# GpSimd's roots moved to other units, the order of some loads changed, small weights loaded as rows and turned on VectorE

## What was changed

The inverse roots of the final norm move from units 13 and 15 to 28 and 31, with their consumer from 23 to 36; the root of the next rows' norm moves from unit 17 to 11, its sums from 13 to 9 and its consumer from 20 to 14. The operands of the last head are loaded in the following period, behind that period's next rows and the rows for the output; the residual's four loads move from the start of the stage to the first attention period, behind its next rows. The small weights (`aff`, `fgt`, `fcb`), which were loaded column by column, come as rows into `turned` and `gth`, and VectorE transposes them in `stage_ssm`. The number of transfers counted by `weights` goes from 117 to 89.

```diff
@@ -125,8 +125,9 @@
         self.fcb = sb("w_fcb", [P, 2, P])
         self.gwt = sb("w_gwt", [NH * HD, NE, NE])
         self.gth = sb("w_gth", [P, 2, P])
-        self.fgt = sb("w_fgt", [P, 2, NH])
-        self.aff = sb("w_aff", [P, 5])
+        self.turned = sb("w_turned", [P, VW])
+        self.aff = sb("w_aff", [P, VW])
+        self.fgt = self.aff[:, 5:5 + 2 * NH]
         self.gb = sb("w_gb", [P, HE])
         self.gbd = sb("w_gbd", [P, NH, NE - 1])
         self.fgw = sb("w_fgw", [P, NH, D])
@@ -289,14 +290,17 @@
                     sp.dma_start(w.fgw[:].rearrange("p n d -> p (n d)"), rows(t["L0_ffn_fgate_w"].rearrange("n d -> (n d)"), P)).then_inc(weights, 16)
                     for i, n in enumerate(("fnorm_g", "fnorm_b")):
                         sp.dma_start(w.vec[:, i, :], rows(t["L0_ffn_" + n], P)).then_inc(weights, 16)
+                    for i, n in enumerate(("ln_g", "ln_b", "fc1_b", "fc2_b", "fnorm_g")):
+                        v_ = t["L0_ffn_" + n]
+                        for m in range(4):
+                            sp.dma_start(w.turned[VW * m + i:VW * m + i + 1, :].rearrange("p (u d) -> p u d", u=2), bass.AP(v_.tensor, v_.offset, [[0, 1], [0, 2], [1, HD]])).then_inc(weights, 16)
+                    for m in range(4):
+                        for h in range(2):
+                            sp.dma_start(w.turned[VW * m + 5 + NH * h:VW * m + 5 + NH * h + NH, :], t["L0_ffn_fgate_w"][:, VW * h:VW * h + VW]).then_inc(weights, 16)
                     for m in range(P // HD):
                         r = slice(HD * m, HD * m + HD)
-                        for i, n in enumerate(("ln_g", "ln_b", "fc1_b", "fc2_b", "fnorm_g")):
-                            sp.dma_start(w.aff[r, i:i + 1], t["L0_ffn_" + n].rearrange("(d o) -> d o", o=1), allow_slow_non_contiguous=True).then_inc(weights, 16)
                         for i in range(2):
-                            sp.dma_start(w.fcb[r, i, r], t[f"L0_ffn_fc{i + 1}_w"].rearrange("o d -> d o"), allow_slow_non_contiguous=True).then_inc(weights, 16)
-                            o = 2 * HD * i + m % 2 * HD
-                            sp.dma_start(w.fgt[r, i, :], t["L0_ffn_fgate_w"][:, o:o + HD].rearrange("k d -> d k"), allow_slow_non_contiguous=True).then_inc(weights, 16)
+                            sp.dma_start(w.gth[r, i, r], t[f"L0_ffn_fc{i + 1}_w"]).then_inc(weights, 16)
 
                 def gate_weights():
                     for n in range(NH):
@@ -361,7 +365,7 @@
                 sp.dma_start(krev_d, kr).then_inc(kr_stored, 16)
                 sp.wait_ge(kr_stored, 16)
                 sp.wait_ge(s_text, 16 * 12)
-                sp.wait_ge(weights, 16 * 117)
+                sp.wait_ge(weights, 16 * 89)
 
             @block.tensor
             def _(pe):
@@ -617,7 +621,8 @@
                 one = ch.step
                 red, op, ts, cp, stt = nc.vector.tensor_reduce, nc.vector.tensor_tensor, nc.vector.tensor_scalar, nc.vector.tensor_copy, nc.vector.scalar_tensor_tensor
                 nc.vector.memset(w.wbd[:], 0.0).then_inc(w_zero, 1)
-                nc.vector.memset(w.fcb[:], 0.0).then_inc(w_zero, 1)
+                nc.vector.memset(w.gth[:], 0.0).then_inc(w_zero, 1)
+                ch.done(nc.vector.memset(w.turned[:], 0.0))
                 nc.vector.memset(w.wvn[:], 0.0).then_inc(w_zero, 1)
                 ch.done(nc.vector.memset(wblk[:], 0.0))
 
@@ -929,7 +934,7 @@
                         mm = pe.matmul(pst[:, g % 2, s, 0:NG], yc[:, D - 1 - (4 * g + s), :, :].rearrange("p s c -> p (s c)"), foldm[:], start=True, stop=True)
                     mm.then_inc(turned, 1)
                 pe.wait_ge(prepared, 1)
-                pe.matmul(psf[:, 1, 0:2 * NH], w.cen[:], w.fgt[:].rearrange("p h k -> p (h k)"), start=True, stop=True).then_inc(wt, 1)
+                pe.matmul(psf[:, 1, 0:2 * NH], w.cen[:], w.fgt, start=True, stop=True).then_inc(wt, 1)
                 pe.wait_ge(wb_ok, 1)
                 pe.wait_ge(psw_out, 3)
                 pe.wait_ge(y1_ok, 16)
@@ -1024,11 +1029,13 @@
                 red, tt, ts, cp = nc.vector.tensor_reduce, nc.vector.tensor_tensor, nc.vector.tensor_scalar, nc.vector.tensor_copy
                 ch.done(nc.vector.memset(w.blkqb[:], 0.0))
                 ch.done(nc.vector.memset(w.blkkb[:], 0.0))
-                ch.done(nc.vector.memset(w.gth[:], 0.0))
                 ch.step(nc.vector.memset(ub[:], 0.0))
                 tt(w.wmix[:, HD:].rearrange("p (e k) -> p e k", e=NE), w.gwt[:, :, 1:NE], bcast(w.gwt[:, :, 0], NE - 1), ALU.subtract).then_inc(mix_ok, 1)
                 gb4 = w.gb[:].rearrange("p (n e) -> p n e", e=NE)
                 ch.done(tt(w.gbd[:], gb4[:, :, 1:NE], bcast(gb4[:, :, 0], NE - 1), ALU.subtract))
+                ch.done(nc.vector.transpose(w.aff[:], w.turned[:]))
+                ch.step(nc.vector.transpose(w.fcb[:].rearrange("p i q -> p (i q)"), w.gth[:].rearrange("p i q -> p (i q)")))
+                ch.done(nc.vector.memset(w.gth[:], 0.0))
                 v.wait_ge(wv_done, 1)
                 tt(w.wvx[:], bmid(psf[0:D, 2, 0:VC], NH), bcast(w.blkk[:].rearrange("p (n e) -> p n e", e=NE)[:, :, 0], VC), ALU.mult).then_inc(mix_ok, 1)
                 v.wait_ge(wv_done, 2)
@@ -1049,7 +1056,7 @@
                 cp(wb[:], psw[:, 0:D]).then_inc(psw_out, 1)
                 ch.done(cp(w.blkqb[:, :, 0:HE], w.blkq[:]))
                 ch.done(cp(w.blkkb[:, :, 0:HE], bmid(w.blkk[:], 3)))
-                ts(w.fgt[:], w.fgt[:], w.aff[:, 4:5], None, ALU.mult).then_inc(prepared, 1)
+                ts(w.fgt, w.fgt, w.aff[:, 4:5], None, ALU.mult).then_inc(prepared, 1)
                 ch.step(tt(w.fgw[:].rearrange("p k (n d) -> p (k n) d", d=HD), w.fgw[:].rearrange("p k (n d) -> p (k n) d", d=HD), bmid(w.vec[:, 1, :], NH * NH), ALU.mult))
                 ch.done(red(w.cgate[:], w.fgw[:], AX.X, ALU.add))
                 v.wait_ge(wt, 2)
@@ -1789,7 +1796,7 @@
         LOGITS, GEXP, MIX = (59, 5), (62, 8), ((63, 65, 67, 69), (8, 9, 10, 11))
         PUT = (47, 60, 83, 5)
         CHECK, BOUND = 25, 51
-        FXNORM, XNORM, LASTNORM = (11, (13, 15), 23), (13, (17,), 20), (71, (74, 76), 80)
+        FXNORM, XNORM, LASTNORM = (11, (28, 31), 36), (9, (11,), 14), (71, (74, 76), 80)
         GATEEXP, FINISH = 82, 86
         assert done_at(1, 2) < LOGITS[0] and done_at(3, 2) - SPAN < LOGITS[1] < done_at(0, 0)
 
@@ -1833,8 +1840,18 @@
             def _(sp):
                 for s_, c in ((xn_ok, 1), (exped, 2), (summed, PB), (free, 1), (acc_free, 2), (stored, 16), (spilled, 16), (result, 1)):
                     sp.sem_inc(s_, c)
-                for n in range(4):
-                    sp.dma_start(h4[:, NA * n:NA * (n + 1), :], xsrc(n)).then_inc(r_load, 16)
+
+                def copies(c, n):
+
+                    qk, mt_ = qk_d[c], mt_d[c]
+                    for i, (qp, kp) in enumerate(zip(TERMS_Q, TERMS_K)):
+                        r = slice(HD * i, HD * i + HD)
+                        sp.dma_start(qop[r, n], qk[qp, D * n:D * n + D].rearrange("(e o) q -> o e q", o=HD)).then_inc(placed[n], 16)
+                        sp.dma_start(kop[r, n], qk[kp, 2 * P + HD * n:2 * P + HD * n + HD]).then_inc(placed[n], 16)
+                    if n == 0:
+                        sp.wait_ge(bound_spilled, c * 48 + 48)
+                        sp.sem_inc(sp_passed, 1)
+                    sp.dma_start(qop[KT:KT + 1, n], rows(mt_[NE * n:NE * n + NE], 1)).then_inc(placed[n], 16)
 
                 def run(p, att, pro, prev):
                     c, d = p + 1, p - 1
@@ -1843,11 +1860,20 @@
 
                         sp.wait_ge(xn_ok, c + 1)
                         sp.dma_start(hb[:], src).then_inc(h_load, 16)
+                    if not att and not prev:
+                        for n in range(4):
+                            sp.dma_start(h4[:, NA * n:NA * (n + 1), :], xsrc(n)).then_inc(r_load, 16)
                     if prev:
                         src = xsrc(d)
 
                         sp.wait_ge(result, d + 1)
                         sp.dma_start(hr[:], src).then_inc(hr_load, 16)
+                    if att:
+
+                        if not isinstance(p, int) or p > 0:
+                            sp.wait_ge(scored, p * NUB)
+                            sp.sem_inc(sp_passed, 1)
+                        copies(p, NH - 1)
                     if pro:
 
                         qk, mt_ = qk_d[c], mt_d[c]
@@ -1864,19 +1890,12 @@
                             sp.dma_start(mt_[:, x * FB:(x + 1) * FB], mt[VW * x:VW * x + HE, :]).then_inc(bound_spilled, 16)
                         sp.wait_ge(spilled, c * 48 + 64)
                         sp.sem_inc(sp_passed, 1)
-                        for n in range(NH):
+                        for n in range(NH - 1):
                             if att:
 
                                 sp.wait_ge(scored, p * NUB + (n + 1) * NU)
                                 sp.sem_inc(sp_passed, 1)
```

(13 more changed lines are left out.)

## What the kernel has to compute

```python
def _L0_ffn_ref(x, hl_w, hl_b, wq, wk, wv, gate_w, gate_b, ...):   # x: (8, 1101, 64), 4 heads, 4 experts, 16 wide
    sx = einsum('bsh,ndh->bnsd', x, hl_w) + hl_b
    q = einsum('bnsd,neod->bneso', sx, wq)
    k = einsum('bnsd,nod->bnso', sx, wk)
    v = einsum('bnsd,nod->bnso', sx, wv)
    att = softmax(einsum('bnesd,bntd->bnest', q, k) * d ** 0.5 + causal)
    qkv = einsum('bnest,bntd->bnesd', att, v)
    gs = softmax(einsum('bnsf,nef->bnse', out, gate_w) + gate_b)      # out: qkv with the experts side by side
    mixed = einsum('bnsed,bnse->bnsd', out.reshape(b, nh, s, ne, d), gs)
    resid = sx[arange(nh), arange(nh)]                                  # sequences 0 to 3 only
    fx = layernorm(mixed + resid, ln_g, ln_b)  as (b, s, nh, d)
    hx = relu(fx @ fc1_w.T + fc1_b);  hx = hx @ fc2_w.T + fc2_b         # zeros of fx stay zero
    hx = layernorm(hx + fx, fnorm_g, fnorm_b)
    return hx * softmax(hx @ fgate_w.T)   # one gate for each head

h = concat([tok(x, W), txt(x_txt, ...)], axis=1)
h = h + attn(layernorm(h), ...)           # a long convolution along the sequence (SSM), gelu, dense, gelu, layernorm
h = h + ffn(layernorm(h), ...)            # the function above
```

## The kernel as it stood

| what | value |
|---|---|
| time, median of 3 runs | 1458.52 us (1451.9 to 1459.27) |
| the profiled execution: its time, its span | 1457.69 us, 1456.0 us |
| busy share: TensorE, VectorE, ScalarE, GpSimd | 77%, 55%, 52%, 30% |
| granted TensorE clock over the span | 0.872 |
| `b_stat` roots on GpSimd | 34, mean 3.218 us |
| idle time of TensorE ahead of the product with the values (L1964), ended by GpSimd's masks | 38.8 us in 21 waits |
| idle time of TensorE ahead of turning the normed rows (L1908), ended by VectorE | 58.5 us in 8 waits, the first 44.8 us |
| the four residual loads: first issue; the first `b_hb` load: issue and landing | 388.05 us; 391.16 us and 396.33 us |

### Its profile

One profiled execution on the slowest core, in us unless ns is written; L12 is line 12 of the kernel. 1 busy time (PEld: TensorE's weight loads), 2 busy tenths in 40 slices (PEclk: granted clock), 3 DMA queues, 4 the chain that ended last, 5 costly groups with the idle time before them and its releaser, 6 DMA issues.

```text
span 1456.0 us, 39257 instructions
## 1 busy us (share of the span) xinstructions
PE 1114.4 (77%) x15223; PEld 608.3 (42%) x15223; DVE 795.1 (55%) x1490; ACT 755.3 (52%) x906; POOL 432.2 (30%) x616
## 2 busy tenths in 40 slices
PE   4898338898053799889879889969978987998932
PEld 3465227675021445344334444435434433443420
DVE  3837474316655373466466457547556746652453
ACT  0231114452001475857757757856865775787830
POOL 2000041002321221423343442542443344354341
PEclk9999659995555898999999989989999999999975
DMA  8997059920407426307304612630730640450000
GB/s 153 204 250 126 5 114 191 201 53 5 101 13 125 57 64 94 49 14 133 69 2 101 89 25 68 89 56 14 143 57 14 123 77 2 103 87 16 2 17 10
DMA packets 120236, 113.50 MB, mean 78 GB/s; under 512 B 74328, under 2 KB 91495, under 8 KB 119925
## 3 DMA queue, kind: packets, MB, share of 16 engines
q1 hardware_dynamic: 116032, 110.59, 40.3%
q10 hardware_dynamic: 3733, 0.60, 0.3%
q0 software_dynamic: 320, 0.04, 0.0%
HBM read 88.07 MB, written 22.95 MB: 76 GB/s over the span
## 4 chain that ended last, share of the span: by engine, by line
PE 41%; issue 10%; ACT 8%; DVE 7%; POOL 4%; DMA 2%; SPq 2%; ACTq 0%; DVEq 0%; POOLq 0%
PE b_pso L1964 15%; PE b_pss L1928 13%; ACT b_pb L2043 8%; PE b_psm L1990 4%; POOL b_stat L2062 2%; PE b_pss L1926 2%; DMA b_hb<-h 2%; PE b_psm L1986 1%; PE b_psm L2007 1%; POOL b_pb L2081 1%; DVE b_rq L2169 1%; PE b_psm L1910 1%; DVE b_ks L2167 1%; PE b_psm L2011 1%; SPq L1875 1%
## 5 line engine op out<-in xcount | busy, mean ns | idle before, releaser
L2043 ACT ACTIVATE b_pb<-b_pss 128x1024 f32<-128x1024 f32 (+2 forms) x736 | 649.2, 939 | 357.2 <-PE b_pss L1928 249.1
L1964 PE MATMUL b_pso<-b_pb,b_vop 128*32 128x128 f32 (+4 forms) x4800 | 414.1, 421 | 38.8 <-POOL b_pb L2081 38.8
L2081 POOL TENSOR_SCALAR_AFFINE_SELECT b_pb<-b_pb 128x256 f32<-128x256 f32 (+1 forms) x544 | 248.5, 477 | 620.4 <-ACT b_pb L2043 617.0
L1928 PE MATMUL b_pss<-b_qop,b_kop 97*32 97x512 bf16 (+3 forms) x6144 | 361.9, 338 | 67.8 <-issue 47.4
L1928 PEld LDWEIGHTS b_pss<-b_qop,b_kop 97*32 97x32 bf16 x6144 | 142.8, 97 | 291.8 <-ACT b_pb L2043 154.6
L1964 PEld LDWEIGHTS b_pso<-b_pb,b_vop 128*32 128x32 f32 x4800 | 162.2, 114 | 125.2 <-POOL b_pb L2081 40.6
L2257 DVE STREAM_TRANSPOSE b_ot<-b_pso 128x512 f32<-128x512 f32 x64 | 45.9, 717 | 158.5 <-PE b_pso L1964 156.1
L2062 POOL TENSOR_TENSOR b_stat<-b_stat,b_mh 128x18 f32<-128x18 f32 x34 | 109.1, 3218 | 35.6 <-DVE b_stat L2336 18.8
L915 PE MATMUL psc<-tz,ub 128*64 128x128 f32 x1152 | 80.7, 284 | 16.8 <-ACT tz L956 8.5
L915 PEld LDWEIGHTS psc<-tz,ub 128*64 128x64 f32 x1152 | 72.5, 142 | 25.0 <-ACT tz L956 12.4
L1990 PE MATMUL b_psm<-b_xt,w_all 65*128 65x384 f32 x144 | 63.4, 562 | 19.0 <-DVE b_rq L2169 16.5
(11 more groups left out here) (391 smaller groups left out, 1334.6 us busy)
## 6 DMA issues: line engine op xcount, KB each, us to landing
b_qop<-qk_parts_b SPq DMA_DIRECT2D x192, 144.0 KB
tz<-taps SPq DMA_DIRECT2D x64, 304.0 KB, 9.6
x<-in_x SPq DMA_DIRECT2D x16, 1024.0 KB, 13.8
qk_parts_b<-b_qs SPq DMA_DIRECT2D x16, 864.0 KB, 5.2
b_kop<-qk_parts_b SPq DMA_DIRECT2D x192, 36.0 KB
qk_parts_b<-b_ks SPq DMA_DIRECT2D x8, 432.0 KB, 4.0
n_late<-id_d SPq DMA_DIRECT2D x1, 2400.0 KB, 9.5
h<-z SPq DMA_DIRECT2D x8, 288.0 KB, 3.2
```

Source lines behind the costliest of these rows:

```text
L1928: mm = pe.matmul(pss[VW * g:VW * g + VW, u % 2, b, col:col + w], lhs, qop[:, n, e, q0:q0 + w], start=True, stop=True, skip_group_check=True)
L1964: mm = pe.matmul(acc, vop[0:P if j < NA - 1 else LAST, j, n, :], rhs, start=(j == 0), stop=(q0 == P * j if x < 2 else j == NA - 1), skip_g ...
L2043: nc.scalar.activation(pb[:, SLOT[un], 0:nb, 0:w], pss[:, s % 2, 0:nb, 0:w], ACT.Exp, scale=float(HD) ** 0.5).then_inc(exped, 1)
L2081: ins = pool.affine_select(out=v_, in_=v_, compare_op=ALU.is_ge, fill=0.0, base=0, pattern=pat, channel_multiplier=-1)
```

## Forecast, written ahead of the run

TensorE, ScalarE and GpSimd in lockstep bound the attention stage, SyncE's issuing the front. Gains and losses 13 + 4 + 28 - 1 - 16 = 28 us gave 1430 us, range 1414 to 1446.

## Measured

The edit saved 3.8% of the run time.

The kernel after takes 1397.39 us (median of 4 runs, 1394.79 to 1405.53) against 1457.99 us before: ratio of the runs 0.9621, 95% interval 0.958 to 0.9663; by the two medians it is 60.6 us less.

The account below looks back on a forecast made before the run.

Parts of the forecast that it names:

- The front: Before the attention stage, SyncE's issuing sets the end; 28 fewer transfers ahead land the text rows 13 us sooner, all counting.
- the turns on VectorE: In the front, the two transposes of the small weights on VectorE were to cost about 1 us.
- The first rows of the attention stage: At the start of the attention stage, the first rows no longer queue behind four other loads: 4 us gained.
- The first period: In the first attention period, late residual loads delay unit 13's masks: about 22 us, less the old 6, 16 us lost.
- their 6 us: In the first period, the next rows come about 6 us sooner with one head of operands fewer ahead.
- The chain: In the first period: residual loads taken about 488 us, some 10 us sums, 6.4 us roots, unit 13's masks near 508.
- the old 6: In the first period before the change, TensorE waits 6.2 us for the next rows; taken off the 22 us loss.
- The full periods: Moving roots out of masked units gains 4 us in each of six full periods and the seventh, 28 us.
- the old waits: In a full period, TensorE waits 2.3 and 2.5 us for masks delayed by 3.2 us roots.
- a small remainder: In full periods, the root at unit 11 still waits for VectorE, delaying the next mask by 1 to 2 us.

## Review

### Why the prediction was right in sign and wrong in size

The main cause of the gain is the move of the final norm's two long roots on GpSimd. They stood at units 13 and 15, whose causal masks GpSimd also makes; each takes about 3.2 us, the masks behind it came late, and TensorE waited 2.31 and 2.46 us for them in a full period and did part of its matmuls there at the lower clock. With those two roots alone moved to units 28 and 31 the kernel took 1403.71 us against 1453.41. There are two smaller gains, the small weights as rows (alone 1446.84 us) and the order of the loads (alone 1445.00 us), both against 1457.58, and one loss: the short root of the next rows' norm, moved in the same change, costs time at its new place.

- **The front: right.** 28 fewer transfers at 0.47 us each were to bring the text rows 13 us sooner, less 1 us for the turns on VectorE. VectorE took the rows 11.7 us sooner, its wait fell from 20.3 to 7.7 us, and this part alone gained 10.7 us. SyncE issued the small weights in 22.4 us for 35.4, the 13 us of the forecast. The 11.7 us are of two traces: four kernels with the old loads have the text rows issued at 169.3 to 171.7 us and four with the new at 160.1 to 163.3, 8.8 us sooner by their means, as the issue of the small weights begins 4.1 us later in the latter by their means; why is not known. The two transposes take 0.19 and 0.39 us.
- **The first rows of the attention stage: right.** Forecast 4 us from no longer queuing behind the residual's loads, 5.2 us in the traces.
- **The first period: the step that failed most.** The forecast lost 16 us there, because it took the residual's four loads to be issued in the first attention period, ahead of VectorE's wait at unit 1. The condition in the diff is `not att and not prev`: they are issued in the pass before, at 374.17 us, 69 us ahead of the first exponential, and VectorE doesn't wait for them. Units 13 to 22 of that period got 2.5 us shorter. The earlier rows did bring their 6 us, with the order of the loads alone (23.6 to 17.6 us), and the short root at unit 11 took most of them back. That is 18.5 us between forecast and trace, the larger part of the miss of 32.6 us. The chain was right and its price somewhat high: with the loads really put into the first period the kernel took 1414.54 us, 17 us above the change, where the forecast had 22 us before it took off the old 6, and units 13 to 22 took 11.9 us more than before the change, where it had 16; the masks began 40.6 us after the period's first exponential (488.51 less 447.89) where the forecast had about 44 (508 less 463.70).
- **The full periods: mechanism right, size too small.** The forecast was 4 us for each of seven periods, 28 us: the old waits, less 1 to 2 us that the short root, now at unit 11, would still cost. Over units 13 to 22 of the seven periods TensorE's idle time, the length of each stretch less its busy time, fell by 27.1 us, so the waits were sized well, in part by luck: 2.3 and 2.5 us less 1 to 2 us make 2.8 to 3.8 us, and the 4.0 us of the first full period (6.18 to 2.18 us) are reached because a third wait went too, 1.41 us for the normed rows, which the forecast didn't name. Of the 2.18 us that stay, 1.82 us are the wait behind the short root. But units 13 to 22 became 37.9 us shorter in the seven periods together. The other 10.8 us are time in the same matmuls, and that is the step that failed here: the sum put TensorE's clock at nothing. In the first full period before the change the granted clock over the stretch was 0.82, and sixteen matmuls took 1.94 us; after it the clock is 1.00 and they take 1.07 us, and the same 190 matmuls are busy for 10.10 us instead of 12.20. More of this kind was left over, as in three of the six full periods after the change the clock still dips to 0.87 or 0.88. The page "TensorE: Matmul & The Clock Gate" of the Trainium skill says in Part 1 that "the default state is throttled, and activity releases the throttle"; the trace of this period agrees, with 0.82 over the stretch with 6.3 us of idle time and 1.00 over the one with 2.3 us.
- **The range.** Its middle held 16 us of a loss that the code doesn't have. Without that term the same sum gives 44 us, 1414 us, the range's lower end; the clock's share, 10.8 us, takes it below.

What the forecast saw as a small remainder is a loss within the change: moving the short root from unit 17 to unit 11 costs. With its norm back at the old units and the final norm's sums behind it, at unit 14 for 11, the kernel with everything else changed took 1383.14 us, 14 us below the change. In the first period after the change GpSimd waits 9.72 us at that root, and TensorE 8.67 us for the masks behind it; with the root back at 17 units 13 to 22 of that period take 16.7 us instead of 21.2. GpSimd takes its instructions strictly in order: the masks of unit 13 stand behind a wait for VectorE's sums, which come in a full period only after part of the last period's mixing, and in the first only when the rows have landed. The specification table of the page "TensorE: Matmul & The Clock Gate" of the Trainium skill calls the queue of GpSimd a strict FIFO; the trace agrees, since in the first period the masks start at 469.75 us, as the root ahead of them, held back until 465.76 us, ends.

The rows of the kernel after for that first period, from the timeline, one row of VectorE and then GpSimd and TensorE:

```profile
465.59 2.55 DVE L2305 TENSOR_TENSOR b_h<-b_h,b_stat 128x2304 f32<-128x2304 f32 x1
...
465.76 4.03 POOL L2081 TENSOR_TENSOR b_statx<-b_statx,b_mh 128x9 f32<-128x9 f32 x1 [9.72 <-DVE b_statx L2219]
469.75 3.44 POOL L2100 TENSOR_SCALAR_AFFINE_SELECT b_pb<-b_pb 128x256 f32<-128x256 f32 x8
...
471.18 1.94 PE L1983 MATMUL b_pso<-b_pb,b_vop 128*32 128x512 f32 x8 [8.67 <-POOL b_pb L2100]
```

Two things stay open. One profile's stages ahead of the first period differ by about 5 us between kernels that are alike there (the first exponential comes at 463.70 us in the kernel before and at 458.97 us with only the roots moved), so single stage starts are no better than that. And the size of what the short root's old place gives is known roughly only: 14 us by the medians, which were taken beside different runs of the kernel before; 11.1 us in units 13 to 22 of the traces; but 6.8 us between the two traces' whole spans, so that other units are longer there by some 4 us, for a reason that stays open.

### What to carry to other kernels

When an engine serves masks and small odd jobs in one order, look for two things at each job's place: whether the units behind it need the engine at once, and whether the job's own input is there by then; a 1.8 us root among masks with its sums ready cost less than the same root at a free unit that waited for them. A wait that recurs in a lockstep loop is worth more than its length where the granted clock of its stretch is below 1: price it by the busy time of the same matmuls in an undisturbed stretch, 10.1 for 12.2 us in one period here. Such a gain need not come in every period: with the same waits of about 2 us the clock still dipped in three periods of six. And read the condition around a moved load to the pass in which it holds before pricing its wait: that was the largest error here, 16 us of forecast loss for a stall that the kernel doesn't have.

### What the runs showed of the hardware

- TensorE's clock fell behind waits that are short beside a period. The same eight matmuls of 512 columns took 1.94 us after waits of 8.67, 14.62 and 23.88 us, 1.14 us after one of 2.31 us, and 1.06 us after one of 1.82 us; the ratio of 1.94 to 1.06 is near that of the two levels, 2.4 and 1.2 GHz. No single wait in the stretch with the granted clock of 0.82 was longer than 2.46 us.
- The time in which SyncE issues isn't a constant of the transfer: four residual loads took 3.90 us to issue in the lead-in pass and 12.49 us behind three heads of operands and the next rows.
- The short root on GpSimd, 128 x 9, took 1.8 us in every period where it stands at unit 17. At unit 11 it took 2.23 us in the full periods and 4.03 us in the first period of the kernel after and of the kernel before with only the roots moved. Each time VectorE had begun an operation just before the root began: one of 128 x 576 that ran on for 0.57 us, and one of 128 x 2304 that ran on for 2.38 us; the root took 0.44 and 2.24 us longer. With the residual loaded late the root began 0.08 us ahead of that 128 x 2304 operation, and took 1.80 us beside it. That the root waits for the operation that began before it fits all these rows, but was not tested by itself.
